# Two more diagonal blocks without a quarter, fewer kept partials, and VectorE turning one block sooner, in a similarity-attention kernel on eight cores

## The diff under test

Six quartered blocks, nine partials a layer, another order of three engines.

- The diagonal blocks of groups 0 and 1 (steps 0 and 4) are quartered too, so 34 blocks of a layer are turned where it was 32.
- Blocks behind the diagonal go in another order for groups 2 to 5, and groups 4, 5 and 6 keep part of their sums in their own PSUM banks: 9 partials a layer where it was 12.
- VectorE turns block s+1 in step s, where it turned block s.
- ScalarE squares block s right behind its relu, where the relu of block s+1 came between.
- TensorE makes similarities two steps ahead up to step 4 and three behind it, where it was three throughout.
- The queue copies keys 4 to 7 between later turned blocks.

```diff
+LATER_GROUPS = {2: (6, 7, 4, 5), 4: (7, 6), 6: ()}
 def blocks_in_order():
...
-            order += inner + [(a, q) for a in range(g + COLUMNS, GROUPS) for q in own]
+            order += inner + [(a, q) for a in LATER_GROUPS[g] for q in own]
...
-QUARTERED = [step for step, (a, g) in enumerate(BLOCKS) if a == g and COLUMNS <= g < GROUPS - COLUMNS]
+QUARTERED = [step for step, (a, g) in enumerate(BLOCKS) if a == g and g < GROUPS - COLUMNS]
...
-AHEAD = 3
+AHEAD, MORE_AHEAD = 2, 4
...
-QUADS_AHEAD_OF = (1, 3)
+QUADS_AHEAD_OF = (1, 3, 5, 7)
...
-Y_BANKS, Z_BANKS = (4, 5), (6, 7)
-PARTIALS = [(g, a) for g in range(0, GROUPS, COLUMNS) for a in range(g + COLUMNS, GROUPS)]
+PARTIALS = [(0, a) for a in range(COLUMNS, GROUPS)] + [(2, 6), (2, 7), (4, 7)]
+Y_BANKS = (4, 5, 4, 5, 6, 7, 4, 5)
+Z_BANKS = (6, 7, 6, 7, 6, 7, 6, 7, 5)
...
-    return min(step + AHEAD, STEPS - 1) + 1
+    return min(step + AHEAD + (step > MORE_AHEAD), STEPS - 1) + 1
...
+def turned_by_dve(step):
+    if step < SQUARES_BY_DVE - 1:
+        return [k for k in TURNED if k == step]
+    return [k for k in TURNED if k == step + 1 or step == k == SQUARES_BY_DVE - 1]
...
-    return PARTIALS.index((first, a)) if a >= first + COLUMNS else None
+    return PARTIALS.index((first, a)) if (first, a) in PARTIALS else None
...
                 for i in range(CHUNKS):
-                    if i in QUADS_AHEAD_OF:
-                        place_quads(TURNED[QUADS_AHEAD_OF.index(i)])
+                    for n in range(QUADS_AHEAD_OF[i - 1] if i else 0, QUADS_AHEAD_OF[i]):
+                        place_quads(TURNED[n])
...
                 for step in range(STEPS):
-                    if step + 1 < STEPS:
-                        relu(step + 1)
+                    if step:
+                        relu(step)
                     if not squared_by_dve(step):
                         square(step)
...
-                    if is_turned(step):
-                        turn_quads(step)
+                    for ahead in turned_by_dve(step):
+                        turn_quads(ahead)
...
                 def wait_bank(kind, step, to):
                     if FIRST_SUM[to] != (kind, step):
                         return
-                    if to[0] == "z":
-                        n = layer * len(PARTIALS) + to[1]
-                        if n >= len(Z_BANKS):
-                            pe.wait_ge(z_used, n - len(Z_BANKS) + 1)
-                    else:
-                        n = layer * GROUPS + to[1]
-                        if n >= len(Y_BANKS):
-                            pe.wait_ge(y_used, n - len(Y_BANKS) + 1)
+                    earlier = bank_user_before(to)
+                    if earlier is not None:
+                        kind, n = earlier
+                        pe.wait_ge(*((z_used, layer * len(PARTIALS) + n + 1) if kind == "z" else
+                                     (y_used, layer * GROUPS + n + 1)))
+                    elif layer:
+                        pe.wait_ge(y_used, layer * GROUPS)
...
                 for step in range(STEPS - 1):
-                    for similar in range(similar_until(step - 1) if step else 0, similar_until(step)):
+                    for similar in range(similar_until(step - 1) + (step - 1 == MORE_AHEAD) if step else 0, similar_until(step)):
                         similarities(similar)
                     for turned_step in turned_until(step):
                         turned_sums(turned_step)
+                    if step == MORE_AHEAD:
+                        similarities(step + AHEAD + 1)
                     weighted_sums(step)
                 last_sums()
-                pe.wait_ge(z_used, (layer + 1) * len(PARTIALS))
+                pe.wait_ge(y_used, layer * GROUPS + Y_BANKS.index(7) + 1)
```

More of the change, by code:

```diff
@@ L173, with bank_of, bank_user_before @@
 LAST_TO = ("y", GROUPS - 1)
-LAST_BANKS = (Y_BANKS[(GROUPS - 1) % len(Y_BANKS)], PAIRS[0])
+LAST_BANKS = (Y_BANKS[GROUPS - 1], PAIRS[0])
 LAST_ADDED = {group_of(to): to for added in EMPTIED for to in added}
+def bank_of(to):
+    return (Z_BANKS if to[0] == "z" else Y_BANKS)[to[1]]
+def bank_user_before(to):
+    earlier = [other for other in FIRST_SUM if bank_of(other) == bank_of(to) and
+               SUMS.index((*FIRST_SUM[other], other)) < SUMS.index((*FIRST_SUM[to], to))]
+    return max(earlier, key=lambda other: SUMS.index((*FIRST_SUM[other], other)), default=None)
 FIRST_KEYS = {a: step for step, (a, g) in reversed(list(enumerate(BLOCKS)))}
@@ L449, in _ @@
                     sp.dma_start(XR[0:C, cols], XS[C:HC, cols]).then_inc(queries_moved[CHUNKS + i], 16)
-                for step in TURNED[len(QUADS_AHEAD_OF):]:
+                for step in TURNED[QUADS_AHEAD_OF[-1]:]:
                     place_quads(step)
@@ L800, in add_sums @@
                     for part in range(2):
-                        add_to_image(group, Y_BANKS[group % len(Y_BANKS)], y_used, part)
+                        add_to_image(group, Y_BANKS[group], y_used, part)
                 def add_partial(n):
@@ L805, in add_partial @@
                     for part in range(2):
-                        add_to_image(PARTIALS[n][1], Z_BANKS[n % len(Z_BANKS)], z_used, part)
+                        add_to_image(PARTIALS[n][1], Z_BANKS[n], z_used, part)
                 def statistics(n):
@@ L1097, in weighted_sums @@
                         half, tile = values_of(a, jj)
-                        sums = PS[half_of(jj % 2), Y_BANKS[g % len(Y_BANKS)], 0:columns_of(step, jj)]
+                        sums = PS[half_of(jj % 2), Y_BANKS[g], 0:columns_of(step, jj)]
                         ins = mm(sums.rearrange("p (c n) -> p c n", n=HALF_BANK), TW[:, half, tile, :],
@@ L1108, in turned_sums @@
                     to = ("y", a) if partial is None else ("z", partial)
-                    bank = Y_BANKS[a % len(Y_BANKS)] if partial is None else Z_BANKS[partial % len(Z_BANKS)]
+                    bank = bank_of(to)
                     wait_turned(pe, n)
```

## What the kernel has to compute

```python
def _L1_conv_ref(x, W):                      # and _L2_conv_ref, the same with its own W
    t = jnp.einsum('bhwc,cd->bhwd', x, W).reshape(B, hw, C)      # hw = 4096 tokens, C = 64
    xf = x.reshape(B, hw, C)
    xn = xf * jax.lax.rsqrt(jnp.maximum(jnp.sum(xf * xf, axis=-1, keepdims=True), EPS))
    sim = jnp.einsum('bic,bjc->bij', xn, xn)                     # symmetric, 4096 x 4096
    sim = jnp.power(jax.nn.relu(sim), 2.0)
    y = jnp.einsum('bij,bjc->bic', sim, t)

x = x + _L0_conv_ref(_gn(x), ...)            # 3x3 convolution
x = x + _L1_conv_ref(_gn(x), L1_conv_W)
x = x + _L2_conv_ref(_gn(x), L2_conv_W)
x = x + _L3_conv_ref(_gn(x), ...)            # gated 1-d convolution
```

## The kernel as it stood

| | |
|---|---|
| median of 3 runs | 433.96 us |
| the profiled execution | 433.41 us, span 431.6 us (cores 429.3 to 431.6) |
| TensorE busy | 419.6 us, 97% |
| VectorE busy | 362.0 us, 84% |
| ScalarE busy | 286.8 us, 66% |
| main DMA queue | 66.76 MB, 64.5% of 16 engines' span |
| 32x32 transposes, full block (L768) | 56 of 4064 ns |
| 32x32 transposes, quarter (L768) | 8 of 1105 ns |
| adding sums or a partial into X (L789) | 76 of 750 ns, and 8 halves |

### Its profile

The page is one execution under the profiler, slowest core; times in us unless marked ns, Lnnn a source line. Parts: engine busy times, 40 slices in busy tenths (PEclk is TensorE's granted clock), DMA queues, the critical chain, the costliest instruction groups (busy, mean ns, idle before and its releaser), DMA issues.

```text
span 431.6 us, 5727 instructions; the slowest of 8 cores (429.3 to 431.6 us)
## 1 busy us (share of the span) xinstructions
PE 419.6 (97%) x2176; PEld 170.1 (39%) x2176; DVE 362.0 (84%) x304; ACT 286.8 (66%) x274; POOL 25.0 (6%) x35
## 2 busy tenths in 40 slices
PE   8998999999999999999998999999999999999996
PEld 7675233333333333333366233333333333333374
DVE  2677997999888988788977976899878988878976
ACT  1417996666767767577527996666757767578524
POOL 4200520000000000000000520000000000000000
PEclk9899999999999999999999999999999999999999
DMA  7400288889864988749810178999974888738811
GB/s 205 151 1 14 45 184 213 217 222 212 204 167 97 219 225 196 179 73 231 191 30 10 45 173 191 214 219 235 210 176 78 220 220 210 179 81 209 189 62 24
DMA packets 42043, 67.12 MB, mean 156 GB/s; under 512 B 5344, under 2 KB 11808, under 8 KB 42016
## 3 DMA queue, kind: packets, MB, share of 16 engines
q1 hardware_dynamic: 42016, 66.76, 64.5%
HBM read 3.83 MB, written 0.26 MB: 9 GB/s over the span
## 4 chain that ended last, share of the span: by engine, by line
PE 81%; DVE 5%; DMA 4%; SPq 3%; ACT 2%; issue 2%; POOL 2%; POOLq 0%; DVEq 0%
PE PS L1099 24%; PE PS L1119 22%; PE PS L1060 13%; PE PS L1068 11%; PE PS L908 3%; PE PS L944 2%; DMA turned_P<-Pq 2%; SPq L438 2%; PE PS L985 1%; DMA X<-in_x_dram 1%; DVE X L789 1%; ACT R L562 1%; DVE Pq L768 1%; POOL XR L489 1%; PE PS L1173 1%
## 5 line engine op out<-in xcount | busy, mean ns | idle before, releaser
L768 DVE STREAM_TRANSPOSE Pq<-P 128x2048 f32<-128x2048 f32 (+1 forms) x64 | 235.2, 3694 | 22.7 <-ACT P L572 9.2
L562 ACT ACTIVATE R<-PS 128x1024 f32<-128x1024 f32 (+1 forms) x144 | 137.3, 998 | 84.8 <-PE PS L1068 84.8
L1099 PE MATMUL PS<-P,TW 128*64 128x512 f32 (+1 forms) x560 | 129.0, 582 | 0.0
L572 ACT ACTIVATE P<-R 128x2048 f32<-128x2048 f32 (+1 forms) x68 | 126.3, 1861 | 0.0
L1060 PE MATMUL PS<-XS 128*128 128x512 f16 (+1 forms) x288 | 107.0, 376 | 4.4 <-ACT R L562 3.9
L1119 PE MATMUL PS<-turned_P,TW 128*64 128x512 f32 (+1 forms) x464 | 109.7, 591 | 0.4 <-DMA turned_P<-Pq 0.4
L1068 PE MATMUL PS<-XR,XS 128*128 128x512 f16 (+1 forms) x286 | 106.3, 373 | 0.0
L789 DVE SCALAR_TENSOR_TENSOR X<-PS,y_unscale,X 64x512 f32<-64x512 f32 (+1 forms) x84 | 60.9, 725 | 20.3 <-PE PS L1119 10.7
L1099 PEld LDWEIGHTS PS<-P,TW 128*64 128x64 f32 x560 | 39.5, 137 | 75.4 <-issue 73.4
L1060 PEld LDWEIGHTS PS<-XS 128*128 128x128 f16 x288 | 27.8, 97 | 81.1 <-issue 47.1
L1119 PEld LDWEIGHTS PS<-turned_P,TW 128*64 128x64 f32 x464 | 28.2, 136 | 58.1 <-issue 56.4
(11 more groups left out here) (109 smaller groups left out, 147.2 us busy)
## 6 DMA issues: line engine op xcount, KB each, us to landing
turned_P<-Pq SPq DMA_DIRECT2D x224, 256.0 KB, 4.7
turned_P<-Pq SPq DMA_DIRECT2D x32, 64.0 KB, 2.2
turned_P<-in_strips_dram SPq DMA_DIRECT2D x3, 512.0 KB, 11.1
XR<-XS SPq DMA_DIRECT2D x20, 64.0 KB, 2.0
X<-in_x_dram SPq DMA_DIRECT2D x4, 256.0 KB, 3.8
turned_P<-in_strips_dram SPq DMA_DIRECT2D x1, 640.0 KB, 9.2
XS<-XR SPq DMA_DIRECT2D x8, 64.0 KB, 3.1
out_dram<-X SPq DMA_DIRECT2D x4, 64.0 KB, 2.1
```

The lines of the kernel that those rows point to most:

```text
L562: nc.scalar.activation(tiles_of(Rr[at % R_SLOTS], step, e), PS[:, bank:bank + 2, 0:cols].rearrange("p z (c n) -> p z c n", n=HALF_BANK), A ...
L572: nc.scalar.activation(Pp[at % P_SLOTS][:, cols], Rr[at % R_SLOTS][:, cols], ACT.Square).then_inc(sq_done, 1)
L768: nc.vector.transpose(Pq[n % Q_SLOTS][:, 0:squares].rearrange("p (b j k r) -> p k j b r", b=QUADS, j=tiles, k=tiles), Pp[at % P_SLOTS][:, ...
L1099: ins = mm(sums.rearrange("p (c n) -> p c n", n=HALF_BANK), TW[:, half, tile, :], tiles_of(Pp[at % P_SLOTS], step, jj // HALF_TILES)[:, jj ...
```

## Measured

Run time went up by 0.96%.

The changed kernel is slower: 437.37 us (median of 4 runs, 437.25 to 438.89) against 433.4 us beside it, a ratio of 1.0096 with a 95% interval of 1.0076 to 1.0116. The forecast was 431.0 us, between 429.3 and 433.0. In the profiled execution the spans of the cores are 431.3 to 436.9 us, where they were 429.3 to 431.6. Executions in which the cores of a die ran at a clearly lower granted clock (477.8 to 511.8 us, four in all) stand in no figure of this document.

A forecast was written before the change was run, and what follows sets the result against it. The prediction took TensorE to bound the kernel; 1.3 us of its work plus 1.8 and 0.5 us of its waits made 3.6 us, of which it kept 3.0. Forecast: 431.0 us, 8 times in 10 between 429.3 and 433.0.

The forecast's parts named there:

- TensorE bounds the kernel, and as VectorE and the DMA engines almost never hold it up, only its own work and its few waits count: Inside both layers' blocks: TensorE's slices are full at full granted clock; VectorE and DMA engines are near nine tenths.
- Each new quarter saves TensorE 0.33 us net, 1.3 us in all: Four new quartered diagonal blocks: TensorE saves 0.42 and 0.43 us, adds 0.43 and 0.09 us; net 0.33 us each, 1.3 us.
- With similarities two steps ahead the waits on ScalarE's relu fall by half, 1.8 us: At a layer's start, making similarities 1 to 3: TensorE's relu waits of 3.9 us fall by half, 1.8 us.
- The last turned block's wait of 0.5 us goes, as VectorE turns sooner, and three partials fewer come off a path that doesn't set the end: Last turned block's 0.5 us DMA wait goes; VectorE's three fewer partials a layer (3 x 2 x 0.75 us) earn nothing.
- The other side as it was named: Both layers, some ten steps: TensorE waits about half a us each, kernel 435.5 us; chance of slower by over 0.3%: 0.08.

## Review

### Why the prediction was wrong

**The main cause.** The quarter of the diagonal block of group 1 has to be placed by four further DMA issues, in the one queue that issues every placement and copy in order. Early in a layer that queue issues without a gap (layer 0, slowest core: from 52.6 us to beyond 82), and the four issues hold it for 2.9 us, right in front of the next full block, for which TensorE then waits (2.25 us in layer 0 on the slowest core). With those four issues moved to GpSimd, same bytes, same turns, same buffers, the kernel took 433.5 us, a ratio of 0.9997 to the kernel before, where the changed kernel has 1.0096. With that block whole it took 432.6 us, ratio 0.9985. With the four issues kept in the queue and three quarters of their bytes left out, the ratio stayed at 1.008.

**TensorE bounds the kernel, and as VectorE and the DMA engines almost never hold it up, only its own work and its few waits count.** This is the step that failed. It was true of the kernel before and was read as slack. The prediction priced what the new quarters do to TensorE and put no price at all on what they add to the queue: eight issues more in each layer. The kernel before already had signs of it: its queue issued as densely (19 placements in 21.1 us from 65.6 us on), and early in a layer seven of the eight cores had one or two waits for a turned block, 0.3 to 0.7 us in all. A wait that is just not there, or barely there, leaves no room for 2.9 us more.

**Each new quarter saves TensorE 0.33 us net, 1.3 us in all.** The size holds: on the slowest core TensorE's busy time is 420.1 us, 1.76 of it from a spell at half clock, so 418.3 against 419.6. Only it was worth less than that. The first block of a layer ends sooner, but the next similarities need keys that VectorE has not written yet; TensorE's waits for keys rose from 0.5 to 2.0 us. With block 0 (the diagonal block of group 0) as the only new quarter they were 2.0 us too and the kernel had a ratio of 0.9985; with neither new block quartered they were 0.5 us and the ratio 0.9955.

**With similarities two steps ahead the waits on ScalarE's relu fall by half, 1.8 us.** Half right. They fell from 3.9 to 1.3 us, but the waits for keys, 1.5 us more, took over a part, so the net is 1.1 us. Most of it comes from the quarter of block 0 and not from the order: with two steps ahead and four quartered blocks every core still waited 3.2 us on the relu, and with the two new quarters alone in the kernel before, three steps ahead, 1.7 to 2.0 us. And with similarities three steps ahead, as before, and six quartered blocks the kernel had a ratio of 1.0065 (1.0049 to 1.0082), a little better than the changed kernel's 1.0096 (1.0076 to 1.0116; the intervals just meet): two steps ahead, TensorE comes sooner to turned blocks that come late (4.1 to 6.5 us of waits, against 2.4 to 4.0 with three).

**The last turned block's wait of 0.5 us goes, as VectorE turns sooner, and three partials fewer come off a path that doesn't set the end.** The wait is gone. The whole change without its two new quarters measured 431.9 us, ratio 0.9955 (0.9941 to 0.997), 2 us faster. The prediction had summed 2.3 us for these parts (1.8 + 0.5). On the slowest cores the waits on the relu are 0.7 us shorter (3.9 to 3.2) and those for turned blocks 0.9 (0.9 to 0.0); which of the parts earns what was not tried one by one.

**What is left with the four issues moved.** The kernel was then level with the kernel before (ratio 0.9997) and not 3 us faster as forecast: 1.8 to 3.1 us of waits for turned blocks and 2.0 us for keys remained.

**The other side as it was named**, some ten waits of half a us behind two-ahead similarities or a bank freed late, 435.5 us, had the sum of the waits about right (5 us; 4.1 to 6.5 measured), the time 1.9 us too low and the cause wrong. The waits are four to seven on a core, two of them long, and no bank comes into them.

**The clock made it worse on some cores.** On the slowest core TensorE stood idle for 2.25 us at 79 to 81 us, and its granted clock then fell from 1.00 to 0.50, that is from 2.4 to 1.2 GHz, for about three and a half us; two groups of products took 5.35 us instead of 3.59. With this, the accounts close to half a us: on that core the listed waits grew by 5.0 us, TensorE's work fell by 1.3, the clock cost 1.8, together 5.5 us, and the span grew by 5.3. On a core whose clock stayed at 1.00 the waits grew by 3.8 us, less 1.3 is 2.5, and the span grew by 2.0. With the four issues moved to GpSimd no core's clock fell within the layers' blocks, so a part of that run's gain is the clock.

Two more suspects were cleared. The copies of keys put back ahead of the placements left the kernel at a ratio of 1.0118. A fourth buffer for the turned squares took VectorE's own waits for a buffer from 21.6 to 8.2 us and left the kernel at 1.0075.

What stays open: how much of the gain with GpSimd comes from block 4's copies starting 5.8 us sooner, why the two quarters cost more in the kernel before (ratio 1.0145 with them alone) than in the changed one, and what it would bring to give the queue's work as a whole to two issuers.

### What to carry to other kernels

When a change saves work on the engine that sets the time, price also what it adds to every queue that feeds that engine, in number of issues and not only in bytes, and look at the stretch where the feeder issues without a gap. An absent wait is not slack; find how long before its use each transfer lands. Savings at the start of a pipeline are worth little where the next input is not ready, so take an engine's saved time as gain only from the stretch where that engine never waits.

### What the runs showed of the hardware

- While the queue has room, one issue costs it 0.59 us whether it carries 16, 64 or 256 KB (the next full block's first two issues of 256 KB, at 73.39 and 74.02 us, took 0.59 us each); of 256 KB copies four in a row took 4.0 to 4.6 us when many were under way. Cutting a turned quarter's copies to a quarter of their bytes changed the time by nothing that can be measured (ratio 1.008 against 1.0096, intervals overlapping). The Trainium skill, "DMA: Bandwidth & Descriptors", section "Rules for kernel authors", says that transfers under 64 KB pay mostly overhead; the traces agree, with these 0.59 us for an issue of 16 KB as for one of 64 KB.
- Moving four issues per layer, of 0.6 us each, to another engine was worth 1% of the kernel, though it moved no byte less. The Trainium skill, the same page, section "Issuing engines are not separate DMA queues", says that several issuing engines "will only save the time on the sequencer it takes to initiate the DMA, which is usually small relative to the DMA itself". The first half agrees with the run; that time was here what the kernel waited for.
- The granted clock fell to 0.50 behind idle times of 2.25 and 2.66 us on two cores of the changed kernel, in layer 0, and not on the six cores whose longest idle time for a turned block was 1.4 to 1.9 us. But on one of the two cores an idle time of 2.27 us in layer 1 brought no fall, with four buffers for the turned squares a core waited 2.69 us and kept 1.00, and with the copies of keys put back the clock of one core fell behind 1.93 us. So the length of that one wait does not decide it by itself.
